# A decoder kernel: cross attention reordered with its quotient in PSUM, and the experts' scores spread by 4 KB loads with tokens scaled in turned form

**Trace summary.** One profiled execution on the slowest core, in us unless ns is written; L12 is line 12 of the kernel. 1 busy time (PEld: TensorE's weight loads), 2 busy tenths in 40 slices (PEclk: granted clock), 3 DMA queues, 4 the chain that ended last, 5 costly groups with the idle time before them and its releaser, 6 DMA issues.

```text
span 382.6 us, 6926 instructions
## 1 busy us (share of the span) xinstructions
PE 339.3 (89%) x2402; PEld 211.0 (55%) x2407; DVE 283.6 (74%) x824; ACT 212.7 (56%) x387; POOL 123.6 (32%) x172
## 2 busy tenths in 40 slices
PE   8969977887264878999999999998999999999995
PEld 3524435565131434676776766765655545556995
DVE  5699788388768967887887997884968466655664
ACT  2877723655634737887787787787145444432000
POOL 5520000233026407454454568573009432000000
PEclk9999998699856999999999999999999999999999
DMA  8300000000000046499200000000000000000001
GB/s 238 107 1 3 0 0 2 0 3 0 2 0 0 1 116 134 126 134 260 63 2 3 1 2 2 3 3 2 1 0 2 0 0 2 0 0 2 3 0 55
DMA packets 11360, 12.12 MB, mean 32 GB/s; under 512 B 1812, under 2 KB 9983, under 8 KB 11135
## 3 DMA queue, kind: packets, MB, share of 16 engines
q1 hardware_dynamic: 10735, 11.30, 12.2%
q10 hardware_dynamic: 592, 0.40, 0.5%
HBM read 9.59 MB, written 2.10 MB: 31 GB/s over the span
## 4 chain that ended last, share of the span: by engine, by line
PE 66%; DVE 21%; ACT 6%; issue 3%; POOL 2%; DMA 1%; DVEq 0%; ACTq 0%; POOLq 0%
PE psum L704 14%; PE psum L828 13%; PE psum L844 7%; PE psum L719 7%; PE psum L694 4%; DVE y L1347 2%; PE psum L437 2%; DVE ring L1626 2%; PE psum L448 2%; PE psum L467 2%; PE psum L796 2%; DVE stats L1330 2%; PE psum L813 2%; PE psum L393 1%; PE psum L419 1%
## 5 line engine op out<-in xcount | busy, mean ns | idle before, releaser
L1626 DVE CUSTOM_DVE_ANT_0 ring<-psum,const 128x512 f32<-128x512 f32 x128 | 80.5, 686 | 17.6 <-PE psum L694 16.8
L1122 ACT ACTIVATE big<-psum 128x512 f32<-128x512 f32 x128 | 69.4, 599 | 14.1 <-PE psum L704 12.6
L1276 POOL TENSOR_SCALAR ring<-ring,tmax 128x512 f32<-128x512 f32 x87 | 60.1, 698 | 45.0 <-DVE tmax L1626 44.4
L704 PE MATMUL psum<-const,ring 128*128 128x128 f32 x512 | 66.1, 278 | 0.9 <-POOL ring L1276 0.9
L704 PEld LDWEIGHTS psum<-const,ring 128*128 128x128 f32 x512 | 54.7, 140 | 15.1 <-POOL ring L1276 7.0
L828 PE MATMUL psum<-big,arena 128*128 128x512 f32 x112 | 50.9, 594 | 0.1
L1177 ACT ACTIVATE sg<-psum 128x512 f32<-128x512 f32 x28 | 16.7, 597 | 31.3 <-PE psum L828 31.2
L918 ACT ACTIVATE big<-psum 128x512 f32<-128x512 f32 (+3 forms) x34 | 21.8, 643 | 20.9 <-PE psum L551 8.7
L719 PE MATMUL psum<-big,vpad 128*32 128x256 f32 x512 | 30.9, 382 | 0.1
L828 PEld LDWEIGHTS psum<-big,arena 128*128 128x128 f32 x112 | 19.9, 190 | 20.2 <-issue 20.2
L1218 POOL TENSOR_TENSOR big<-big,nmx 128x616 f32<-128x616 f32 x8 | 9.7, 1216 | 63.1 <-DVE nmx L1487 63.1
(11 more groups left out here) (277 smaller groups left out, 582.8 us busy)
## 6 DMA issues: line engine op xcount, KB each, us to landing
arena<-in_w SPq DMA_DIRECT2D x2, 1024.0 KB, 14.7
qk_parts<-arena SPq DMA_DIRECT2D x12, 128.0 KB, 2.1
big<-qk_parts SPq DMA_DIRECT2D x8, 128.0 KB
big<-qk_parts SPq DMA_DIRECT2D x8, 96.0 KB
x<-in_x SPq DMA_DIRECT2D x2, 256.0 KB, 3.9
big<-qk_parts SPq DMA_DIRECT2D x8, 64.0 KB
out_x<-x SPq DMA_DIRECT2D x2, 256.0 KB, 2.3
const<-in_const SPq DMA_DIRECT2D x1, 486.5 KB
```

The costliest lines, as they stand in the source:

```text
L704: last = pe.transpose(bank[4 + i % 3][:, k * P:(k + 1) * P], tw[:, i % 8, k * P:(k + 1) * P], ident)
L1122: act.activation(pT[:, pair % 2, i % 2, :, (j // 2) * P:(j // 2 + 1) * P], bank[4 + i % 3].rearrange("p (k n) -> p k n", k=4), ACT.Exp, sc ...
L1276: pool.tensor_scalar(tw[:, i % 8, :], tw[:, i % 8, :], -1.0, tmax[:, i % 8:i % 8 + 1], ALU.mult, ALU.add).then_inc(s["shifted_pool"], 1)
L1626: dve.tensor_tensor_reduce(out=tw[:, i % 8, :], in0=bank[i % 4], in1=cst("dist")[:, at:at + S], scale=1.0, scalar=-3.0e38, op0=ALU.mult, o ...
```

**Old kernel.**

| what | value |
|---|---|
| device time, median of 3 runs | 385.74 us (383.92 to 386.45) |
| the profiled execution, its own time | 384.88 us |
| its span | 382.6 us |
| PE busy | 339.3 us (89%) |
| DVE busy | 283.6 us (74%) |
| ACT busy | 212.7 us (56%) |
| POOL busy | 123.6 us (32%) |
| chain that ended last, by engine | PE 66%, DVE 21%, ACT 6%, issue 3%, POOL 2%, DMA 1% |

**Reference program.**

```python
# layer 0, cross attention (Q scaled by depth ** -0.5, K and V halves of ctx)
logits = jnp.einsum('bhqd,bhkd->bhqk', Q, K) + b[0]
logits = logits + -1e+30 * (1.0 - mask)
weights = jax.nn.softmax(logits, axis=-1)
out = jnp.einsum('bhqk,bhkd->bqhd', weights, V)     # written here in its final layout
x = x + out
...
# layer 1, experts: xt is the normalised x, 1024 tokens x 128
scores = jax.nn.softmax(xt @ wg, axis=-1)
top_scores, sel = jax.lax.top_k(scores.T, CAPACITY)
routed = xt[token_idx] * top_scores.reshape(-1, 1)
h = jax.nn.silu(jnp.einsum('ecd,edh->ech', routed, w1)) * jnp.einsum('ecd,edh->ech', routed, w3)
routed_out = jnp.einsum('ech,ehd->ecd', h, w2).reshape(-1, dim)
out = jnp.zeros_like(xt).at[token_idx].add(routed_out)
```

**Change tried.**

- Experts: the scores of all eight experts are copied by expert, turned once on TensorE, stored as eight rows of 4 KB in DRAM and loaded back, one row to all 128 partitions, for experts 1 to 7 (`srows`, two buffers). GpSimd multiplies the turned tokens `yT` with that row straight into `ysT`, in halves of 512 columns. The turning on TensorE and the copies on ScalarE for experts 1 to 7 are gone.
- Cross attention: the scores of tile t + 2 are issued before the turning of tile t; the exponentials of the first two tiles are issued before the first copy; the quotient is written in place in PSUM and added to x from there, and the semaphore that frees the bank is signalled by the addition.
- Feed-forward: the second half of the quantised tokens is turned and copied after the first product and the first SiLU.
- Random features: of every four absolute values one is taken on ScalarE, and the sine no longer waits for the absolute value.
- Some semaphores give way to the engine's own chain of waits.

Hunks that only rename semaphores or pass the new DRAM tensor are left out.

```diff
@@ -258,7 +258,9 @@
         tri_bf = sb("tri_bf", [P, P], BF16)
         all_bf = sb("all_bf", [P, P], BF16)
         smask = sb("smask", [P, NT, NE])
-        ys = big[:, 0:2 * NT * P].rearrange("p (k t d) -> p k t d", k=2, t=NT)
+        srows = big[:, 0:2 * NT * P].rearrange("p (k n) -> p k n", k=2)
+        scT = sb("scT", [NE * NT, P])
+        sc8_by_expert = sb("sc8_by_expert", [P, NE, NT])
         ysT = big[:, 2 * NT * P:4 * NT * P].rearrange("p (k n) -> p k n", k=2)
         hmoe = [big[:, (4 + 2 * e) * NT * P:(6 + 2 * e) * NT * P].rearrange("p (k n) -> p k n", k=2) for e in range(6)]
         hmoe += [ring[:, 4 * k:4 * k + 4, :].rearrange("p (k a) n -> p k (a n)", k=2) for k in range(2)]
...
@@ -376,6 +380,13 @@
             sp.dma_start(w1[:, :, :], w1_in.rearrange("e d h -> d e h")).then_inc(experts_in, 16)
             sp.dma_start(w3[:, :, :], w3_in.rearrange("e d h -> d e h")).then_inc(experts_in, 16)
             sp.dma_start(w2[:, :, :, :], w2_in.rearrange("e (c p) d -> p e c d", p=P)).then_inc(experts_in, 16)
+            sp.wait_ge(s["scT_ready"], 1)
+            sp.dma_start(rows_dram.rearrange("e (t n) -> (e t) n", n=P), scT[:, :]).then_inc(rows_stored, 16)
+            sp.wait_ge(rows_stored, 16)
+            for e in range(1, NE):
+                if e >= 3:
+                    sp.wait_ge(s["tokens_ready"], 2 * (e - 2))
+                sp.dma_start(srows[:, e % 2, :], rows_dram[e].rearrange("(a n) -> a n", a=1).to_broadcast([P, NT * P])).then_inc(rows_loaded[e % 2], 16)
             for b in range(B):
                 sp.wait_ge(s["acc_done"], 2 * NE - 1 + b)
                 sp.dma_start(out[b].rearrange("(t p) d -> p t d", p=P), x[:, TB * b:TB * (b + 1), :]).then_inc(s["out_done"], 16)
...
@@ -577,13 +588,13 @@
             for t in range(NT):
                 if t == 0:
                     pe.wait_ge(s["wT_ready"], 2)
+                if t + 2 < NT:
+                    x_scores(t + 2)
                 if t == NT - 1:
                     x_values(t - 1)
                 x_turn(t)
                 if t >= 2:
                     x_turn_back(t - 2)
-                if t + 2 < NT:
-                    x_scores(t + 2)
                 if 1 <= t < NT - 1:
                     x_values(t - 1)
             x_values(NT - 1)
...
@@ -596,11 +607,15 @@
             pe.wait_ge(s["gsc_ready"], 1)
             pe.matmul(bank[3][:, 0:2], lhsT=cst("ones", 1), rhs=gsc[:, 0, :], start=True, stop=True).then_inc(s["gscb_psum"], 1)
             xps = [bank[b].bitcast(BF16) for b in range(B)]
-            for b in range(B):
+
+            def turn_xq(b):
+
                 pe.wait_ge(s["xq_ready"], b + 1)
                 for t in range(TB * b, TB * b + TB):
                     last = pe.transpose(xps[b][:, (t % TB) * P:(t % TB + 1) * P], xq[:, t * P:(t + 1) * P], ident_bf[:, :])
                 last.then_inc(s["xqT_psum"], 1)
+
+            turn_xq(0)
             pe.wait_ge(s["act_ready"], 1)
             for u in range(2 * NFC):
                 b, c = divmod(u, NFC)
...
@@ -611,6 +626,8 @@
                     last = pe.matmul(bank[2 + 2 * (u % 3) + w], lhsT=wguT[:, (w * NFC + c) * P:(w * NFC + c + 1) * P],
                                      rhs=xqT[:, b * S:(b + 1) * S], start=True, stop=True)
                 last.then_inc(s["gu_psum"], 1)
+                if u == 0:
+                    turn_xq(1)
                 if u == 3:
                     pe.wait_ge(s["len_ready"], 1)
                     pe.matmul(bank[1][0:SC, 0:B], lhsT=cst("tri", SC)[:, 0:SC], rhs=lens_f[:, :], start=True, stop=True)
...
@@ -805,21 +822,15 @@
                                      start=True, stop=True)
                 last.then_inc(s["ysT_psum"], 1)
 
-            def turn_ys(e, b):
-
-                pe.wait_ge(s["ys_ready"], e)
-                pe.wait_ge(s["ysT_ready"], 2 * e + b)
-                for t in range(TB * b, TB * b + TB):
-                    last = pe.transpose(bank[0][:, (t % TB) * P:(t % TB + 1) * P], ys[:, e % 2, t, :], ident)
-                last.then_inc(s["ysT_psum"], 1)
+            def turn_scores():
+
+                pe.transpose(bank[7][0:NE * NT, 0:P], sc8_by_expert[:, :, :].rearrange("p e t -> p (e t)"), ident).then_inc(s["scT_psum"], 1)
 
             def hidden(g):
 
                 e, u = divmod(g, 4)
                 c, b = divmod(u, 2)
-                if 1 <= u <= 2 and e + 1 < NE:
-                    turn_ys(e + 1, u - 1)
-                pe.wait_ge(s["ysT_ready"], 2 * e + b + 1)
+                pe.wait_ge(s["tokens_ready"], 2 * (e - 1) + b + 1)
                 if g < 7:
                     pe.wait_ge(s["ab0_read"], g - 2)
                 else:
...
@@ -877,17 +888,17 @@
             unscaled(0, 1)
             for w in range(2):
                 unscaled(1, w)
-            pe.wait_ge(s["s_ready"], 1)
+            pe.wait_ge(s["s_ready"], 2)
+            turn_scores()
             for b in range(B):
                 spread_scores(b)
+            pe.wait_ge(s["scT_ready"], 1)
             for w in range(2):
                 unscaled(2, w)
             pe.wait_ge(s["ysT_ready"], 2)
             count(0)
-            turn_ys(1, 0)
             for w in range(2):
                 unscaled(3, w)
-            turn_ys(1, 1)
             g = 4
             for r in range(1, len(SEL_SHIFTS)):
                 while g < min(4 * NE, FREED[r] + 3):
...
@@ -981,13 +992,17 @@
                 copy(oT[:, b * S:(b + 1) * S], bank[4 * b]).then_inc(s["oT_ready"], 1)
 
             for u in range(16):
-                act.wait_ge(s["fabs_ready"], u + 1)
+                act.wait_ge(s["frac_ready"], u + 1)
                 b, i = divmod(u, 2 * FC)
                 if i < TB:
                     o = [kfeat[:, TB * b + i, f, :] for f in range(2)]
                 else:
                     o = [qfeat[:, i - TB, f, b * S:(b + 1) * S] for f in range(2)]
                 act.activation(o[0], frac[:, u % 3, :], ACT.Sin, scale=TWO_PI).then_inc(s["feat_ready"], 1)
+                if u % 4 == 3:
+                    link(act.activation(fabs[:, u % 3, :], frac[:, u % 3, :], ACT.Abs))
+                else:
+                    act.wait_ge(s["fabs_ready"], u - u // 4 + 1)
                 act.activation(o[1], fabs[:, u % 3, :], ACT.Sin, scale=-TWO_PI, bias=cst("halfpi")).then_inc(s["feat_ready"], 1)
                 if u == 7:
                     copy_kvT(0)
...
@@ -1015,9 +1030,16 @@
                     act.wait_ge(s["oxt_psum"], t - 1)
                 copy(oxs[:, t % 2, :], bank[t % 2][:, 0:2 * P]).then_inc(s["oxs_ready"], 1)
 
-            for t in range(NT):
+            def x_exponents(t):
+
                 act.wait_ge(s["lx_ready"], t + 1)
                 act.activation(lx[:, t % 3, :, :], lx[:, t % 3, :, :], ACT.Exp).then_inc(s["px_ready"], 1)
+
+            x_exponents(0)
+            x_exponents(1)
+            for t in range(NT):
+                if t >= 2:
+                    x_exponents(t)
                 if t >= 2:
                     copy_sums(t - 2)
                 act.wait_ge(s["pxT_psum"], t + 1)
...
@@ -1033,9 +1055,13 @@
                 link(act.activation(csq[:, :], ctx_sb[:, b, :], ACT.Square, accum_out=csum[:, b:b + 1]))
             act.activation(csum[:, :], csum[:, :], ACT.Sqrt, scale=1.0 / CTX, bias=cst("eps", SC)).then_inc(s["csq_ready"], 1)
             act.activation(unread[:, 0:2], clips[:, :], ACT.Silu)
-            for b in range(B):
+
+            def copy_xqT(b):
+
                 act.wait_ge(s["xqT_psum"], b + 1)
                 copy(xqT[:, b * S:(b + 1) * S], bank[b].bitcast(BF16)[:, 0:S]).then_inc(s["xqT_ready"], 1)
+
+            copy_xqT(0)
             act.wait_ge(s["act_ready"], 2)
             for u in range(2 * NFC):
                 b, c = divmod(u, NFC)
...
@@ -1043,6 +1069,8 @@
                 if u >= 4:
                     act.wait_ge(s["hf_ready"], u - 3)
                 act.activation(sg[:, u % 4, :], bank[2 + 2 * (u % 3)], ACT.Silu, scale=iscale[:, c:c + 1]).then_inc(s["sg_ready"], 1)
+                if u == 0:
+                    copy_xqT(1)
 
 
 
...
@@ -1150,25 +1178,17 @@
             norm(5, apart=True)
             act.wait_ge(s["lgm_ready"], 1)
             act.activation(lg[:, :, :], lg[:, :, :], ACT.Exp).then_inc(s["lge_ready"], 1)
-            def copy_ysT(e, b):
-                act.wait_ge(s["ysT_psum"], 2 * e + b + 1)
-                copy(ysT[:, e % 2, b * S:(b + 1) * S], bank[0]).then_inc(s["ysT_ready"], 1)
-
+            act.wait_ge(s["scT_psum"], 1)
+            copy(scT[:, :], bank[7][0:NE * NT, 0:P]).then_inc(s["scT_ready"], 1)
             act.activation(unread[:, 6:8], clips[:, :], ACT.Silu)
             for b in range(B):
                 act.wait_ge(s["ysT_psum"], b + 1)
                 copy(ysT[:, 0, b * S:(b + 1) * S], bank[b]).then_inc(s["ysT_ready"], 1)
             for g in range(4):
-                if g in (1, 2):
-                    copy_ysT(1, g - 1)
                 act.wait_ge(s["a0_ready"], g + 1)
```

(75 more changed lines are left out.)

**Effect.** The kernel now needs 1.1% less time.

The change took 381.22 us (median of 4 runs, 378.61 to 383.43) against 385.22 us before (383.92 to 386.45): ratio 0.9891, 95% interval 0.9851 to 0.9931. That is 4.0 us by the medians where 9.6 were forecast, and the time lies 0.4 us above the upper end of the forecast's range, 380.8. Some executions of a kernel are slower as a whole and ratios leave them out, so a ratio can differ from that of two medians.

What follows compares the result with a forecast made beforehand. The prediction took TensorE alone to bound the experts' products with w1 and w3, and VectorE cross attention from the fifth tile. Savings of 4.2 + 4.4 + 0.7 + 0.3 = 9.6 us; forecast 376.3 us, range 372.0 to 380.8.

Steps and rivals of the forecast that it cites:

- 14 x 0.44 = 6.2 us, all of it goes: Experts' products with w1 and w3: 0.44 us of turning between runs of products, 14 times, all saved, 6.2 us.
- I take 2 us back: Before expert 1: waiting for the scores' store, 512 KB load and half a multiplication costs 2 us.
- the 4.2 forecast: Experts: net gain of 4.2 us, from 6.2 us of turnings less 2 us for expert 1's wait.
- Cross attention: 4.4 us: Cross attention: quicker additions to x and scores issued before the turning together save 4.4 us.
- its two parts: Cross attention: earlier scores fill part of a 4.27 us wait, about 2 us; quicker additions, 0.6 x 4 = 2.4 us.
- Feed-forward and random features: 0.7 and 0.3 us: Feed-forward: first product no longer waits for the second turning, 0.7 us; random features: 0.3 us, since TensorE leads there.

Runs made afterwards that it cites:

- the front part alone: The kernel before with the changes to cross attention, feed-forward start, random features and semaphores, without the experts' part: 385.04 us against 384.87, ratio 0.9982.

**Why the prediction was wrong: the turnings behind a count had been nearly free, and the clock took most of the front stages' gain.**

The forecast was 376.3 us, from a sum of 9.6 us (which would give 376.1 from the 385.74 us known then); measured were 381.22 against 385.22 us, ratio 0.9891. The direction was right, the size was not.

**The main cause of what was measured.** Most of the gain is that of the experts' part: TensorE no longer turns the tokens of experts 1 to 7, and the seven experts' products take 54.13 us for 57.16. The kernel before with that part alone took 382.35 us against 384.87 (ratio 0.9888, 0.9839 to 0.9937), which is the whole change's ratio, though by the medians only 2.5 of its 4.0 us. All the rest of the change alone took 385.04 us against 384.87 (0.9982, 0.9951 to 1.0013): nothing that can be measured. Between the two profiles 3.2 us were gained (span 379.4 for 382.6 us), 6.4 less than forecast. Of these, 2.9 were lost between the feed-forward part and softmax attention, most of them with TensorE's clock, and 2.1 are missing in the experts.

**Experts: "14 x 0.44 = 6.2 us, all of it goes".** This was the first step that failed. The trace before showed 0.44 us of turning between groups of products with TensorE busy all along, and it was read as 0.44 us each to be saved. Two of the fourteen turnings stood ahead of expert 1's products; the other twelve were worth 5.3 us by this reading, and 3.0 came. Six of the fourteen, five of them among these twelve, stood right behind a count of the search. There VectorE runs three small operations (0.29 us each) and one product (0.69 us), and the second unit of products behind the count waits for that product; the one unit between is only 1.72 us. The kernel before had one count in the middle of its products with no turning behind it, and its chain shows the wait there:

```profile
298.92 0.45 PE psum L853 x8
299.36 1.77 PE psum L828 x4
301.14 0.08 issue
301.22 1.95 PE psum L828 x4
```

These eight products took 3.81 us (299.36 to 303.17) where eight take 3.44 elsewhere. So the profile before could have told the price: about 0.37 us for each count that loses its turning. The timeline of the kernel after shows the wait that came up when the turning had gone:

```profile
319.41 0.61 PE L864 MATMUL psum<-tmp,all_bf 128*128 128x128 bf16 x8
...
320.06 0.29 DVE L1775 SCALAR_TENSOR_TENSOR tmp<-psum,tmp 128x128 f32<-128x128 f32 x1 [2.56 <-PE psum L864]
...
320.38 0.29 DVE L1777 TENSOR_REDUCE psum<-tmp 128x8 f32<-128x128 f32 x1
320.71 0.29 DVE L1779 TENSOR_TENSOR tmp<-psum,jbits 128x128 int32<-128x128 int32 x1
...
321.04 1.29 DVE L1732 TENSOR_TENSOR big<-psum,sg 128x512 f32<-128x512 f32 x2
...
321.85 0.30 PEld L839 LDWEIGHTS psum<-big,arena 128*128 128x128 f32 x2 [0.88 <-issue]
```

VectorE's first product ends at about 321.7 us, and TensorE's next weights come at 321.85, behind 0.88 us idle where 0.24 is usual. The view calls it "issue", since no matching signal was found for it. So an expert fell from 8.19 to 7.69 us and not to the 7.3 us of its products and its count. Two runs show it from both sides. With each count moved one unit earlier, so that two units cover VectorE's work, an expert takes 7.37 us and the kernel 377.64 us (0.9775 of the kernel before). With four turnings put back behind each count, an expert takes 7.76 us: 0.07 us for 0.45 us of work. The rest of what the twelve turnings did not bring, about 0.3 us, went at expert 1's first twelve products (5.42 for 5.15 us).

**The way to expert 1: "I take 2 us back".** This was sized well: the store took 1.8 us (2.1 were taken), loads of 512 KB landed in 3.7 us (3 to 5 were estimated), and GpSimd's half of a multiplication took 1.28 us where about 1 was taken. From the experts' logits to expert 1's first product took 11.04 us for 10.11, although two turnings of 0.44 us had gone from it, which makes 1.8 us of the 2; TensorE waited 1.65 us there, and in the kernel before not at all. What was left out is that this wait can also cost clock: in two other kernels with the same part TensorE waited 3.13 and 1.98 us there and the granted clock fell behind it; in three profiles it waited 1.65, 1.67 and 1.71 us and the clock held. Net the experts brought about 2.1 us of the 4.2 forecast.

**Cross attention: 4.4 us.** The mechanism was right, and 3.9 us were there in the trace after (97.80 for 101.72 us). That the sum came so close is partly luck, for its two parts were off in opposite ways. Scores issued before the turning brought the fifth tile's logits 2.9 us forward (77.94 for 80.81 us) where 2.0 were forecast, and the three tiles from there to the eighth brought 1.25 us more (87.23 for 91.35) by the quicker addition, where the forecast had 2.4 for four: a tile took 3.1 us for 3.5, not 2.9. The addition to x took 0.29 us in all eight tiles, four of them with GpSimd at work beside it, where it had taken 0.93 us in the tiles beside GpSimd's subtraction. The Trainium skill, page "SBUF — State Buffer", section "SBUF: two separate sides", says that VectorE and GpSimd share one pair of SBUF ports as an exclusive lock, and that a VectorE operation with two SBUF inputs contends for it with a GpSimd operation that reads SBUF. The trace agrees: the four slow additions ended 0.14 us after GpSimd's subtraction each time, and with one operand in PSUM they take 0.29 us beside it.

**What had no term at all: TensorE's clock.** This was the second step that failed: every stage was priced at the clock that it had before. Once VectorE was no longer the limit, TensorE ran ahead in cross attention and then waited 1.59 us for the seventh tile's exponential. The granted clock fell to 0.50 behind that wait, at 88 us, in the profile of the front part alone, and in two more kernels with this front part at 88 to 90 us; in the whole change's own profile, and in the one with the counts moved, it held there. In the kernel before it falls too, but only at 101 us, when TensorE's part in cross attention is over. With 14 and 8 small products that nobody reads put into that wait and a later one of 1.05 us, the front part alone took 381.74 us and not 385.04 (0.9902, 0.9874 to 0.9931), and the clock stayed full until after 96 us. Cross attention ended at 97.36 us with the waits filled, at 99.80 with them open and at 101.72 in the kernel before. So the front part's gain is there when the clock holds, and about half of it goes with this one fall; the rest went with the further fall told below, which the profile with the filled waits was also spared. The Trainium skill, page "TensorE: Matmul & The Clock Gate", section "A second HAM failure mode: psum-queue depth-cycling", tells of a kernel in which TensorE idles briefly and often between groups of matmuls, and the clock goes back and forth. This case agrees in part: the clock fell behind a short wait here too, but a single one of 1.59 us, and it then stayed at its lower level until after 110 us.

**A further fall, open.** In the profile of the whole change the clock also fell from 137 to 145 us and most of the 2.9 us lost between the feed-forward part and softmax attention went there: the second query and key projection took 3.78 us for 2.00. From the end of cross attention to the first scores of softmax attention took 48.3 to 48.4 us in the three profiles with this fall and 45.6 to 46.1 in the five without. One of the three had the old front stages, so their new order need not be its cause. Nor does what TensorE did just ahead of it decide alone: in the kernel before it worked 0.62 of the 2 us from 138 us on and kept its clock, and in the kernel after 0.62 of the 2 us from 134 us on and lost it. More idle products ahead of it proved nothing: that kernel took 383.96 us, and four kernels without them had no fall there either. What decides it was not found.

**Feed-forward and random features: 0.7 and 0.3 us.** The first gave 0.4 us (4.3 gained at 108.26 us against 3.9 at 97.80). The second shows 0.15 us (56.85 for 57.00 us at the end of its stage), no more than between executions: the kernel with the old random features and the experts' part stood at 56.81 us.

**What to carry to other kernels.**

Work taken off a busy engine is worth its length only where nothing else is nearly due at the same place. Before you multiply a piece by its count, take each place where it stands, find the engine's next wait behind it, and ask by how much that wait was covered; 0.44 us of turning was worth 0.43 in one place and 0.07 in the other (together the 0.50 us by which an expert became shorter). When you unburden one engine, look for the waits that TensorE gets in its place, since behind a wait of 1.6 us the clock can take half of what the change saved; a few products that nobody reads may keep the gain, and it is worth a run with them before the change is called useless.

**What the runs showed of the hardware.**

- One wait of 1.59 us inside a stage that otherwise keeps TensorE busy was followed by a fall of the clock in three profiled executions and not in two others (it held behind 1.60 us in the profile of the change). The timed spread shows it too: 382.06 to 386.00 us with the waits open, 380.70 to 382.84 us with them filled.
- Reading one operand from PSUM and writing the quotient back into PSUM in place cost VectorE nothing: 0.30 us for 0.29.
- GpSimd's multiplication of two full SBUF operands of 128x512 took 1.3 us at its fastest here and 1.38 us in the mean, against 1.91 us for 128x1024 with the second operand spread from one value a row. The new form costs GpSimd 2.8 us an expert for 1.9; it had the time.
- A row of 4 KB loaded to all 128 partitions (512 KB) landed in 3.7 us in the median (3.6 to 4.7), as long as 256 KB of x took at the start (3.7 and 3.9 us). TensorE's products beside these loads were no slower (0.433 us against 0.429).
